# SyncE's transfers reordered, and the last group's adapter softmax moved to every second step, in a four-layer transformer kernel

### What does this kernel compute?

```python
# attention A with an adapter, T = 1024, C = 1024, 32 heads of 32
qkv = x @ w_attn.T;  q, k = rope(q), rope(k)
y = softmax(causal(q k^T / sqrt(32))) v
aqkv = adapter_wte @ w_attn.T                      # 10 adapter rows
ascores = q ak^T / sqrt(C)
y = y + gating * softmax(ascores) av               # over the 10 adapter keys
x = x + y @ w_proj.T
# then ffn with sparsemax-routed LoRA, attention B (8 heads of 16), ffn again
```

### What was edited?

Seven things change. (1) In SyncE's order of a group, a row of maxima goes ahead of stacks and denominators of the same step; the denominators move from step 7 to 8, the weight loads from (16, 30, 36) to (22, 35, 38), the stacks from (27, 29, 40) to (27, 33, 45). (2) In the last group SyncE's adapter work comes at the end of a step: its 24 adapter value transfers and 7 result loads are spread over steps 1 to 22 and the projection's weights over four steps. (3) In each group with a next one, Pool does the previous result before the second rope half; two rope roundings of ScalarE move to steps 15 and 19. (4) In the last group Pool takes the previous group's result at steps 7 to 12. (5) The adapter softmax does a tile every 2 steps in place of 3, and its last multiplication is split: a small one by the gate on VectorE, and the large one on Pool. (6) The adapter's products come every 3 steps from step 24 in place of every 2 from step 32; ScalarE copies each out of the bank and Pool adds it, in place of one addition on VectorE. (7) Some semaphores are merged.

```diff
-        ROPE_DVE_AT, ROPE_HI_AT = ((1, 3), (9, 11), (15, 16), (22, 23)), (7, 13, 18, 25)
+        ROPE_DVE_AT, ROPE_HI_AT = ((1, 3), (9, 11), (15, 16), (22, 23)), (7, 15, 19, 25)
-        WEIGHTS, STACKS = (16, 30, 36), (27, 29, 40, 3)
-        DENOMINATORS, STORE, ADAPTER_STORE = 7, 16, 41
+        WEIGHTS, STACKS = (22, 35, 38), (27, 33, 45, 3)
+        DENOMINATORS, STORE, ADAPTER_STORE = 8, 16, 41
...
+        LAST_ADD, LAST_ZERO, LAST_RESULT = 7, 8, 12
...
             if not more:
-                a_result_add(pool, g - 1)
-                a_result(pool, g - 1)
-                pool_adapter_zero(pool)
                 for k in range(HA.slots):
+                    if k == LAST_ADD:
+                        a_result_add(pool, g - 1)
+                    if k == LAST_ZERO:
+                        pool_adapter_zero(pool)
+                    if k == LAST_RESULT:
+                        a_result(pool, g - 1)
                     pool_adapter(pool, k)
                 return
             pool_a_rope(pool, g + 1, 0)
             if not first:
                 a_result_add(pool, g - 1)
-            pool_a_rope(pool, g + 1, 1)
-            if not first:
                 a_result(pool, g - 1)
-            for i in (2, 3):
+            for i in (1, 2, 3):
                 pool_a_rope(pool, g + 1, i)
...
             for k in range(HA.slots):
-                if not more:
-                    sp_adapter(sp, k)
                 if k in WEIGHTS and more >= 2:
                     sp_a_weights(sp, g + 2, WEIGHTS.index(k))
                 if k == STACKS[3]:
...
                     sp_y(sp, *result)
+                if k == STORE and not first:
+                    sp_a_result_store(sp, g - 1)
+                if (k + 4) % HA.n == 0 and ((k + 4) // HA.n < 4 or more):
+                    sp_max_rows(sp, g, (k + 4) // HA.n, last=not more)
+                if k in STACKS[:3] and more:
+                    sp_stack(sp, g + 1, STACKS.index(k))
                 if k == DENOMINATORS and not first:
                     sp_a_result_denominators(sp, g - 1)
-                if k == STORE and not first:
-                    sp_a_result_store(sp, g - 1)
-                if k in STACKS[:3] and more:
-                    sp_stack(sp, g + 1, STACKS.index(k))
-                if (k + 4) % HA.n == 0 and ((k + 4) // HA.n < 4 or more):
-                    sp_max_rows(sp, g, (k + 4) // HA.n, last=not more)
...
+                if not more:
+                    sp_adapter(sp, k)
...
-        AD_FIRST, AD_STEP = 3, 3
-        AD_MAX, AD_EXP, AD_SUM, AD_TURN, AD_HI, AD_LO = 1, 2, 3, 6, 6, 7
-        AV_FIRST, AV_STEP = AD_FIRST + AD_STEP * (TT - 1) + AD_LO + 1, 2
+        AD_FIRST, AD_STEP = 3, 2
+        AD_MAX, AD_EXP, AD_SUM, AD_TURN, AD_HI, AD_LO = 1, 2, 3, 5, 5, 6
+        AV_FIRST, AV_STEP = AD_FIRST + AD_STEP * (TT - 1) + AD_LO + 1, 3
...
+        ATTENDED_AT = (1, 3, 5, 9, 11, 13, 21)
+        AV_AT = (9, 10, 11, 13, 14, 15, 17, 18, 21, 22, 22, 22)
+        PROJ_WEIGHTS_AT = (33, 34, 37, 38)
...
-            if k == 20:
-                sp.wait_ge(yt_out, 16 * (G - 1))
-                for g in range(G - 1):
-                    sp.dma_start(y_sum[:, g, :], yt_dram[g]).then_inc(ad_yin, 16)
...
-                dve.scalar_tensor_tensor(out=e, in0=e, scalar=gate[:, 0:1], in1=inv.unsqueeze(2).broadcast_to([P, NH, AK]),
-                                         op0=ALU.mult, op1=ALU.mult).then_inc(ad_p, 1)
+                dve.wait_ge(ad_rec, 2 * t + 1)
+                dve.tensor_scalar(inv, inv, gate[:, 0:1], None, ALU.mult).then_inc(ad_rec, 1)
...
+            g = av_group(k, 1)
+            if g is not None and g < G - 1:
+                act.wait_ge(ad_mm, g + 1)
+                if g:
+                    act.wait_ge(ad_y, g)
+                act.copy(av_sb[:], av_banks(g)).then_inc(ad_out, 1)
...
+            t = ad_tile(k, AD_SUM)
+            if t is not None:
+                e, inv = a_e[:, t % 2, :, :], a_s[:, t % 2, 2, :]
+                pool.wait_ge(ad_rec, 2 * t + 2)
+                pool.tensor_tensor(e, e, inv.unsqueeze(2).broadcast_to([P, NH, AK]), ALU.mult).then_inc(ad_p, 1)
+            g = av_group(k, 1)
+            if g is not None and g < G - 1:
+                if g == 0:
+                    pool.wait_ge(ad_yin, 16 * (G - 1))
+                pool.wait_ge(ad_out, g + 1)
+                pool.tensor_tensor(y_sum[:, g, :], y_sum[:, g, :], av_sb[:], ALU.add).then_inc(ad_y, 1)
```

More of the change, by code:

```diff
@@ L190, in build_program @@
         y_sum = Region(keep.at - CC * T * 4)("y_sum", [P, G, T], F32)
-        pa_lo = Region(over_w + CC * HALF * 4)("pa_lo", [P, AH, T], F32R)
+        over = Region(over_w + CC * HALF * 4)
+        pa_lo = over("pa_lo", [P, AH, T], F32R)
+        av_sb = over("av_sb", [P, T], F32)
         att = Region(keep.at)
@@ L322, in __init__ @@
                 self.src_hi, self.src_lo = sem(f"{n}src_hi"), sem(f"{n}src_lo")
-                self.v_hi, self.v_lo, self.fill = sem(f"{n}v_hi"), sem(f"{n}v_lo"), sem(f"{n}fill")
+                self.v_hi, self.v_lo = sem(f"{n}v_hi"), sem(f"{n}v_lo")
                 self.aug_in = [sem(f"{n}aug_in{i}") for i in range(2)]
@@ L338, in build_program @@
         own_w_hi, own_w_lo = sem("own_w_hi"), sem("own_w_lo")
-        g_bias, g_tile, g_out = sem("g_bias"), sem("g_tile"), sem("g_out")
+        g_tile, g_out = sem("g_tile"), sem("g_out")
         tab_in = sem("tab_in")
@@ L349, in build_program @@
         ad_pt, ad_phi, ad_plo = sem("ad_pt"), sem("ad_phi"), sem("ad_plo")
-        ad_yin = sem("ad_yin")
+        ad_yin, ad_out, ad_y_last = sem("ad_yin"), sem("ad_out"), sem("ad_y_last")
         ad_mm, ad_y, ad_hi, ad_lo, ad_lo_last = (sem(n) for n in ("ad_mm", "ad_y", "ad_hi", "ad_lo", "ad_lo_last"))
@@ L503, in pool_start @@
             pool.wait_ge(c_set, 7)
-            pool.memset(raw(kst[96:98, :, :]), 1.0).then_inc(SA.fill, 1)
-            pool.wait_ge(SA.fill, 1)
-            pool.memset(raw(vst[:, :, :, 2 * HD:VROW]), 1.0).then_inc(SA.fill, 1)
+            pool.memset(raw(kst[96:98, :, :]), 1.0).then_inc(c_set, 1)
+            pool.wait_ge(c_set, 8)
+            pool.memset(raw(vst[:, :, :, 2 * HD:VROW]), 1.0).then_inc(c_set, 1)
             for part in range(3):
@@ L1259, in pe_a @@
             pe.wait_ge(at_lo, 1)
-            pe.wait_ge(SA.fill, 2)
+            pe.wait_ge(c_set, 9)
             early = pe_job(pe, 1, Q0)
@@ L1329, in dve_a @@
             dve.wait_ge(y_mul, G)
-            dve_adapter_y(dve, G - 1, rden[:])
+            dve_adapter_y_last(dve)
             dve.wait_ge(ad_hi, G)
@@ L1354, in av_banks @@
         def av_banks(g):
-            q = 2 * (g % 2)
+            q = 0 if g < AV_ONE_PAIR else 2 * (g % 2)
             return banks[:, q:q + 2, :].rearrange("p b n -> p (b n)")
+        AV_ONE_PAIR = 3
         def sp_adapter_scores(sp, c):
@@ L1370, in sp_adapter @@
                 sp_adapter_scores(sp, AH - 1)
-            if k in (9, 13, 16):
+            if k in ATTENDED_AT:
+                g = ATTENDED_AT.index(k)
+                if g == 0:
+                    sp.wait_ge(yt_out, 16 * (G - 2))
+                elif g == G - 2:
+                    sp.wait_ge(yt_out, 16 * (G - 1))
+                sp.dma_start(y_sum[:, g, :], yt_dram[g]).then_inc(ad_yin, 16)
+            if k in AV_AT:
                 sp.wait_ge(av_zero, 1)
@@ L1374, in sp_adapter @@
                 v = av_dram.rearrange("s k (g j d) -> k s g j d", g=G, d=HD)
-                g3 = (9, 13, 16).index(k)
-                for j in range(4):
+                for g3, j in [divmod(n, 4) for n, at in enumerate(AV_AT) if at == k]:
                     r0 = (4 * g3 + j) * AK
@@ L1380, in sp_adapter @@
                                      v[:, s, g3::3, j, :]).then_inc(av_in, 16)
-            if k == 20:
-                sp.wait_ge(yt_out, 16 * (G - 1))
-                for g in range(G - 1):
-                    sp.dma_start(y_sum[:, g, :], yt_dram[g]).then_inc(ad_yin, 16)
-            if k == 32:
-                sp.wait_ge(rope_done, rope_count(G - 1, 3))
-                sp_dense_weights(sp, Dense("proj"), 0, first=True)
+            if k in PROJ_WEIGHTS_AT:
+                q = PROJ_WEIGHTS_AT.index(k)
+                if q == 0:
+                    sp.wait_ge(rope_done, rope_count(G - 1, 3))
+                sp_dense_weights(sp, Dense("proj"), 0, first=True, parts=(q,))
         def sp_adapter_last(sp):
@@ L1428, in pe_adapter @@
                     pe.wait_ge(av_in, 16 * 24)
-                elif g == 1:
+                elif g == AV_ONE_PAIR:
                     pe.wait_ge(SA.max_used, HA.items * 4 * G)
                 else:
-                    pe.wait_ge(ad_y, g - 1)
+                    pe.wait_ge(ad_out, g if g < AV_ONE_PAIR else g - 1)
                 for h in range(2):
@@ L1457, in dve_adapter @@
                 dve.reciprocal(inv, total).then_inc(ad_rec, 1)
-                dve.wait_ge(ad_rec, t + 1)
```

(17 more changed lines are left out.)

### What did one profiled run look like?

The page is one execution under the profiler, slowest core; times in us unless marked ns, Lnnn a source line. Parts: engine busy times, 40 slices in busy tenths (PEclk is TensorE's granted clock), DMA queues, the critical chain, the costliest instruction groups (busy, mean ns, idle before and its releaser), DMA issues.

```text
span 1132.9 us, 15636 instructions; the slowest of 8 cores (1122.5 to 1132.9 us)
## 1 busy us (share of the span) xinstructions
PE 1031.5 (91%) x5304; PEld 780.3 (69%) x5304; DVE 757.1 (67%) x1826; ACT 570.7 (50%) x1175; POOL 296.3 (26%) x189
## 2 busy tenths in 40 slices
PE   2998999999999999999999885789998999998858
PEld 2776767776776777777777652568885888886647
DVE  7756777777777777677777786663575325827752
ACT  3506766776667676676767753661212010217610
POOL 2114423524325324325324020040041000014310
PEclk9989999999999999999999966789998999997969
DMA  7032152342433442332531524317202003125101
GB/s 243 19 84 72 48 128 58 87 110 57 114 85 81 104 98 69 89 97 72 122 78 50 125 69 149 102 44 269 75 1 74 1 7 124 74 54 123 44 1 37
DMA packets 39469, 94.47 MB, mean 83 GB/s; under 512 B 13502, under 2 KB 14558, under 8 KB 39390
## 3 DMA queue, kind: packets, MB, share of 16 engines
q1 hardware_dynamic: 39102, 92.43, 29.8%
q0 software_dynamic: 288, 1.05, 0.3%
HBM read 47.09 MB, written 10.44 MB: 51 GB/s over the span
## 4 chain that ended last, share of the span: by engine, by line
PE 72%; DVE 9%; DMA 6%; SPq 5%; issue 3%; ACT 3%; POOL 1%; ACTq 0%; DVEq 0%; POOLq 0%
PE banks L817 17%; PE banks L1842 14%; PE banks L702 9%; PE banks L587 6%; PE banks L653 5%; DMA qst<-m_row_lo 3%; PE banks L455 2%; PE banks L844 2%; PE banks L2076 2%; PE banks L2181 2%; PE banks L1832 2%; PE banks L2150 1%; PE banks L1780 1%; SPq L639 1%; PE banks L656 1%
## 5 line engine op out<-in xcount | busy, mean ns | idle before, releaser
L665 ACT ACTIVATE banks<-banks 128x512 f32<-128x512 f32 (+3 forms) x384 | 184.2, 480 | 157.0 <-PE banks L656 82.2
L681 DVE TENSOR_TENSOR prob_lo<-banks,prob_hi 128x512 fp32r<-128x512 f32 (+3 forms) x384 | 210.9, 550 | 9.0 <-ACT prob_hi L674 8.7
L614 DVE CUSTOM_DVE_ANT_0 banks<-banks,mask_max 128x128 f32<-128x128 f32 (+3 forms) x256 | 126.5, 495 | 95.1 <-PE banks L587 94.8
L674 ACT CAST prob_hi<-banks 128x512 fp32r<-128x512 f32 (+3 forms) x384 | 185.0, 482 | 8.3
L653 PE MATMUL banks<-qst,kst 98*128 98x512 f32 (+3 forms) x384 | 139.9, 364 | 29.4 <-DMA qst<-m_row_lo 25.1
L587 PE MATMUL banks<-kst,qst 96*128 96x512 f32 (+3 forms) x384 | 156.1, 408 | 8.6 <-DVE m_part L614 4.2
L702 PE MATMUL banks<-prob_hi,vst 128*66 128x512 f32 (+3 forms) x384 | 135.1, 352 | 3.5 <-ACT y_out L717 3.5
L817 PE MATMUL banks<-xt_hi,wq_hi 128*128 128x512 f32 x336 | 134.6, 401 | 2.0 <-DVE vst L924 1.6
L817 PE MATMUL banks<-xt_hi,wq_lo 128*128 128x512 f32 x336 | 134.0, 399 | 0.0
L817 PE MATMUL banks<-xt_lo,wq_hi 128*128 128x512 f32 x336 | 133.3, 397 | 0.0
L702 PE MATMUL banks<-prob_lo,vst 128*66 128x512 f32 (+3 forms) x384 | 132.4, 345 | 0.0
(11 more groups left out here) (279 smaller groups left out, 1953.2 us busy)
## 6 DMA issues: line engine op xcount, KB each, us to landing
wq_raw<-w_qkv_dram SPq DMA_DIRECT2D x24, 512.0 KB, 4.5
X<-x_in_dram SPq DMA_DIRECT2D x8, 1024.0 KB, 9.6
qst<-srcq_hi SPq DMA_DIRECT2D x64, 128.0 KB, 2.4
kst<-srck_hi SPq DMA_DIRECT2D x64, 128.0 KB, 2.4
w_raw<-w_base_dram SPq DMA_DIRECT2D x12, 512.0 KB, 5.2
qst<-srcq_lo SPq DMA_DIRECT2D x32, 128.0 KB, 2.4
kst<-srck_lo SPq DMA_DIRECT2D x32, 128.0 KB, 2.4
y<-y_out SPq DMA_DIRECT2D x64, 64.0 KB, 2.1
```

Source lines behind the costliest of these rows:

```text
L614: dve.tensor_tensor_reduce(out=scores, in0=scores, in1=mask_max[:, HALF - (k1 - k0):HALF], scale=1.0, scalar=LOWEST, op0=ALU.add, op1=ALU. ...
L665: act.activation(scores, scores, ACT.Exp, scale=SCALE_A).then_inc(SA.exp_done, 1)
L674: act.copy(phl[0][:, u % HA.ring, 0:q1 - q0], main_bank(u)[:, 0:q1 - q0]).then_inc(SA.hi_done, 1)
L681: dve.tensor_tensor(phl[1][:, u % HA.ring, 0:q1 - q0], main_bank(u)[:, 0:q1 - q0], raw(phl[0][:, u % HA.ring, 0:q1 - q0]), ALU.subtract).t ...
```

### How fast was the old version?

| what | value |
|---|---|
| time, median of 3 | 1132.7 us (1131.6 to 1153.29) |
| the profiled execution's own time | 1134.72 us, span of its slowest core 1132.9 us |
| busy: PE, DVE, ACT, POOL | 1031.5, 757.1, 570.7, 296.3 us |
| 80 us of steady work (250 to 330 us): PE, DVE, ACT, POOL busy | 77.66, 60.05, 55.13, 30.39 us, PE clock 1.00 |
| 700 to 712 us: PE busy, bytes moved | 1.05 us, 297 GB/s, PE clock 0.50 |
| 712 to 726 us: PE, DVE, ACT busy | 11.49, 13.10, 11.00 us |
| the projection's first product after the last group | 755.15 us |

### What was expected?

The prediction took TensorE to bound the steady groups, interrupted by waits for the row of maxima. From 1132.7 us it took 5 us (steady groups) and 9 us (last group: 12 less 3), giving about 1118 us, range 1106 to 1129 us.

### Did it help?

The kernel now needs 1.2% more time.

| | before | changed |
|---|---|---|
| median time | 1133.7 us | 1146.5 us |
| ratio, with its 95% interval | | 1.0118 (1.0098 to 1.0139) |
| profiled execution: slowest core | 1132.9 us | 1144.1 us |
| first adapter tile turned, median of the cores | 655.8 us | 647.9 us |
| projection's first product, median of the cores | 752.7 us | 744.8 us |

I predicted 1118 us. The spans by core show at once that the kernel didn't become slower everywhere.

What follows compares the result with a forecast made beforehand.

Steps and rivals of the forecast that it cites:

- 5 us from the steady groups: Six groups with predecessor and successor: sending the row of maxima first saves about 1 us each, minus a little: 5 us.
- What I took off: Steady groups: a little off the gain, as ScalarE and VectorE may wait for Pool, which does the previous result first.
- 12 us from the third head's row: Last group: spreading SyncE's loads and putting the row ahead removes nearly all of TensorE's largest wait: 12 us.
- 3 us given back by the adapter's new schedule: Last group: extra ScalarE and Pool work per result, with VectorE relieved but packed closer, loses 3 us, net 9 gained.
- The way to the other side: From step 25, Pool's passes and ScalarE's copies pace every step; rope waits slow steady groups: 1136 us, no separate chance.
- Its companion: Steady groups: rope waits slow each by 1.5 us, helping eat both gains in the 1136 us case; no separate chance.

### Why was the prediction wrong?

I had forecast 1118 us: 1132.7 us less 5 us in the steady groups (the head groups ahead of the last, whose steps also prepare the next group) and 12 us in the last group for the third head's row of maxima, plus 3 us given back by the adapter's new schedule. All cores were taken to keep the clock they had before.

- **The main cause of the slower time is the granted clock of a pair of cores in the ffn's dense products, a thing I hadn't reckoned with.** I had summed waits on one core. In the changed kernel two cores of a pair run the ffn's products at 0.81 of the clock from 857 to 1020 us: they end at 1144 us, the six others at 1121 to 1126 us. That is 18 to 22 us on the slowest core. On another occasion all six executions took 1143 us or more, with 4 and 5 as the pair in the trace. Without the drop the change would be about 0.6% faster: its slowest undisturbed core ends at 1126 us, where the kernel before had its slowest at 1133 us.
- **Where the drop comes from stays open.** With either half of the change alone (only the steady groups, or only the last group) 3 of 13 executions were lengthened; the kernel before, which also shows such drops, had 5 of 28. With both halves' transfers and the old softmax schedule it was 4 of 6, so ScalarE's and Pool's new work isn't needed for it. Putting the seven loads back in one piece ahead of the row brought a median of 1135.9 us (4 of 10 lengthened); a uniform rest of 8.4 to 9.7 us in the same place left the drop in 4 of 4, at 1155.6 us and above. So a rest of TensorE in the last group doesn't by itself prevent it. One reading remains: the kernel before has delays of another length on every core (10.7 to 18.1 us for the rows of maxima in the last group) and the changed one has none, so the two cores of a pair come to the dense products nearer to each other, 2.0 to 2.9 us on the mean in the kernels that mostly drop, 4.6 to 5.8 us in the others. It is argued, not shown: nobody moved one core of a pair alone. Some of the traces speak against it as the whole reason. In the changed kernel's own trace the pair 0.5 us apart kept its clock and one 1.6 us apart lost it; with the last group's part alone TensorE waits at most 1.2 us for rows of maxima there, and yet that kernel mostly keeps the clock; and in two variants a pair was at 0.81 from about 40 us on, long before the last group.
- **"5 us from the steady groups": the mechanism was right, the size was half.** With that part alone the ratio is 0.9907, 10.5 us. I had counted 1 us for each of six groups, from a look at one group, and taken something off for Pool's earlier result. In the kernel before, TensorE stood 9.5 to 11.9 us for rows of maxima on each core ahead of the last group, in 9 or 10 waits; with the part alone 0.4 us are left. What I took off was small: in the trace of that part ScalarE and VectorE wait 1.4 and 0.8 us for Pool's rope on core 7 in 80 us.
- **"12 us from the third head's row": right.** The last group's transfers, with Pool's later result there, are worth 12.8 us (0.9907 to 0.9794, give or take 4 us), and the row is sent at 684.97 us in place of 701.17 us.
- **"3 us given back by the adapter's new schedule": this term was mis-sized, 17 us.** With all transfers in their new order but the old adapter schedule the slowest core ended at 1107.3 and 1111.2 us in the two executions at full clock, against 1126.0 us for the changed kernel's slowest undisturbed core. I had added ScalarE's and Pool's work to each engine's load. Neither engine is full in the stage of the adapter's products: ScalarE is busy 36 and Pool 33 of 51 us. For each product ScalarE copies the bank, Pool adds, ScalarE rounds, Pool subtracts; both engines work in program order, so ScalarE waits 11.7 us for Pool, and the score blocks' roundings stand behind that wait; VectorE then waits 28.3 us for them. The period is 6.57 us, and the eight products, first to last, take 44 us where they took 22. With the additions back on VectorE and nothing else changed the stage took 33 to 35 us and the kernel 1118.35 us in the one execution that kept its clock, 9.5 us less than the changed kernel would take at full clock. From the first turned tile of the adapter's scores to the projection's first product the median core of the changed kernel took 97.2 us, of this one 85.6 us, of the one with the whole old schedule 82.9 us. By these stages the round trips between ScalarE and Pool, with the 7 us of copies that go with them, cost 12 of 14 us. The rest (tiles every second step, products every third, the split multiplication) wasn't taken apart.
- **The way to the other side that I had named** (Pool's two passes and ScalarE's copies as a chain that paces every step from the 25th on) came true, and alone ate the gain of the last group: with the steady groups as before the kernel stood at 1.0036. Its companion, rope waits that slow each steady group, did not come. I had put this way at 1136 us, within 2% of the kernel before, and gave 4% to anything slower than that; the measured 1146.5 us lay beyond 1136 us for the clock's sake.
- **The sum that the runs give:** 1133.7 - 10.5 (steady groups) - 12.8 (transfers of the last group) + 17 (adapter's schedule) = 1127 us at full clock, and 19 us more by the pair at 0.81, 1146 us. The 1127 us lie within my 1106 to 1129 us, but by luck: a gain that was twice what I had counted hid part of a cost that was nearly six times as large. The last group's two terms can be tried on their own: 1133.9 - 12.8 + 17 = 1138 us, and the kernel with the last group's part alone had a median of 1137.9 us.

### What carries over to other kernels?

Work that is moved to another engine is costed by the round trips that it makes between in-order engines, not by the load it adds: a copy that waits for a third engine holds up all that stands behind it in its own queue. On eight cores, read the spans and the granted clock of every core before any wait: the slowest core sets the time, and here a pair's clock took 19 us where the change gave 6 or 7. A wait that is read in one group is summed over all groups before it is priced: a look at one group gave 5 to 6 us for the rows of maxima, the sum some 10 us. Try the parts of a change apart; here one of three parts cost more than either of the others gave.

### What did the runs show of the hardware?

- TensorE's granted clock had a third level beside 0.5 and 1.00, 0.81. Two cores of a pair went to it between 857 and 858 us of their own time and kept it for 162 us of dense products, while the other cores stayed at 1.00; it ended at 1020 us with the products still running. At 0.81 a stretch of 120 us held 491 recorded products in place of 565.
- It isn't bound to the ffn's dense products: in the kernel with the transfers' order alone, cores 0 and 1 were at 0.81 from about 40 to 400 us, in the steady groups, and in the one with the additions back on VectorE cores 4 and 5 from about 42 to 283 us.
- How often it came differed by program and by occasion: 12 of 12 executions of the changed kernel were lengthened, and of the kernel before 1 of 4, 1 of 17 and 3 of 7 on three occasions.
- A delay of 8.4 to 9.7 us that was nearly the same on every core left 4 of 4 executions lengthened; with one that differed from core to core (0.9 to 5.3 us) it was 4 of 10. The two were run on different occasions.
